# Low one-hots made ahead and kept in DRAM, edge groups summed in pairs, and a packed ring of codes in a graph network kernel

### Which function is being tuned?

```python
# x (6250, 256), src/dst (100000,), dst sorted, edge_attr (100000, 64)
ei   = concatenate([x[src], edge_attr], -1)
core = maximum(ei @ W1 + b1, 0) @ W2 + b2
msg  = sigmoid(ei @ Wg + bg) * core
agg  = segment_sum(msg, dst)                  # "the edge stage"
x    = layernorm(x + layernorm(agg + x) * gamma + beta)
for _ in range(2):                            # "the two hops", with self loops and degree norms
    h = segment_sum(h[row] * norm, col)       # h starts as x
x    = layernorm(x + log_softmax(h @ W.T + b))
```

### Which lines change?

Pairs now begin with group 0. In each of the first 75 groups VectorE makes four low one-hots (300 of the 479) into one room of two halves, at the end of its list for the group, after a wait until those of the group before are stored; SyncE stores them in DRAM with two transfers behind the load of edge attributes. In the first hop a ring of five slots (four low one-hots each) is filled from DRAM, the first five loads by SyncE, the others by ScalarE between its evacuations. The codes lie packed in one room, so that more of them are ahead; each is made as soon as TensorE has read what it overwrites. Two sets of semaphores become one, without other effect.

```diff
-CODES = 5
+LATE_LOWS = 10
-CODES_AHEAD = CODES - 2
+LOWS, LOW_SLOTS, LOW_GROUPS, LOW_BEHIND = 4, 5, 75, 7
...
-        paired = range(begins[0], 2 * PAIRED)
+        paired = range(0, 2 * PAIRED)
...
+            def store_lows(n):
+                if 0 <= n < LOW_GROUPS:
+                    sp.wait_ge(S["low_made"], n + 1)
+                    for half in range(2):
+                        sp.dma_start(lows_saved[n, :, LOWS // 2 * P * half:LOWS // 2 * P * (half + 1)],
+                                     low_new[half].rearrange("p j n -> p (j n)")).then_inc(S["low_kept"], 16)
+            def load_edges_in_order(first, last):
+                for i in range(first, last):
+                    for s in range(2):
+                        load_ea(i, s)
+                        store_lows(2 * i + s - LOW_BEHIND)
...
+        def load_lows(engine, n):
+            engine.dma_start(low_back[n % LOW_SLOTS].rearrange("p j n -> p (j n)"), lows_saved[n]).then_inc(
+                S[f"low_back{n % LOW_SLOTS}"], 16)
...  (TensorE, build)
+                    if a < SAVED and a % LOWS == 0:
+                        pe.wait_ge(S[f"low_back{a // LOWS % LOW_SLOTS}"], 16 * (a // LOWS // LOW_SLOTS + 1))
...  (ScalarE, hops)
                     evacuate(e)
+                    while in_order and lows_called < LOW_GROUPS and (
+                            LOWS * (lows_called - LOW_SLOTS + 1) + 1 <= tile_entries[e][-1] + 1):
+                        load_lows(act, lows_called)
+                        lows_called += 1
...  (VectorE)
+            def make_lows(turn, s, g):
+                if g >= LOW_GROUPS:
+                    return
+                wait_count(dve, S["low_kept"], 2 * 16 * g)
+                for j in range(LOWS):
+                    n = plan.tile(LOWS * g + j)
+                    last = nc.vector.tensor_scalar(low_new[j // 2][:, j % 2, :], wide[:, 0:P], low_c[:, n:n + 1], None,
+                                                   ALU.is_equal)
+                last.then_inc(S["low_made"], 1)
...
                 at_group(lower_msg(1), i, s, 0)
+                at_group(make_lows, i, s, 0)
...
-                wait_count(dve, S["built"], a - CODES + 2)
-                nc.vector.tensor_scalar(low[:, :], wide[:, 0:P], low_c[:, n:n + 1], None, ALU.is_equal)
+                wait_count(dve, S["built"], code_after[a])
+                if a >= SAVED:
+                    nc.vector.tensor_scalar(low, wide[:, 0:P], low_c[:, n:n + 1], None, ALU.is_equal)
```

More of the change, by code:

```diff
@@ L223, in gnn_kernel @@
     w_l_saved = nc.dram_tensor("w_l_saved", (P, KC * H), F32, kind="Internal").ap()
+    lows_saved = nc.dram_tensor("lows_saved", (LOW_GROUPS, P, LOWS * P), F16, kind="Internal").ap()
     counts_saved = nc.dram_tensor("counts_saved", (NM - BLOCKS, P, NB, P), F16, kind="Internal").ap()
@@ L292, in gnn_kernel @@
                 ("last_scale", "last_mean", "last_less", "last_shift", "less_top", "sums", "lse")))
-        NODE_AT, CODES_AT, CODE_ROOM = 102016, 102784, 1824
+        NODE_AT, CODES_AT = 102016, 102784
         assert 91712 + STEP * HP * 4 <= 99968 and NODE_AT + 608 + 8 * CHUNK <= CODES_AT and KC == 2
         assert EDGE_AT + NB * PITCH * 2 <= NODE_AT and LAST_AT + 16384 <= CODES_AT + 1568
-        codes_at = [CODES_AT + CODE_ROOM * n for n in range(CODES)]
-        codes = [at(f"codes{n}", where, [P, NB * WIDEST], F16) for n, where in enumerate(codes_at)]
-        low_hot = [at(f"low_hot{n}", where + 1568, [P, P], F16) for n, where in enumerate(codes_at)]
+        SAVED = LOWS * LOW_GROUPS
+        CODE_ROOM = 110624 - CODES_AT
+        codes, code_after, code_at = [], [], []
+        for a in range(NA):
+            columns = NB * plan.unit(entry_of[a])[2]
+            size = (2 * columns + 31) // 32 * 32
+            first = code_at[-1][1] if a else 0
+            if first + size > CODE_ROOM:
+                first = 0
+            over = [b for b in range(a) if code_at[b][0] < first + size and first < code_at[b][1]]
+            lows = a - LATE_LOWS + 2 if a >= SAVED else 0
+            code_after.append(max([b + 1 for b in over] + [lows, code_after[-1] if a else 0]))
+            code_at.append((first, first + size))
+            codes.append(at(f"codes{a}", CODES_AT + first, [P, columns], F16))
+        low_new = [at(f"low_new{half}", where, [P, LOWS // 2, P], F16) for half, where in enumerate((112256, 119168))]
+        low_back_at = [124160 + 1024 * n for n in range(3)] + [110624 + 1024 * n for n in range(2)]
+        low_back = [at(f"low_back{n}", where, [P, LOWS, P], F16) for n, where in enumerate(low_back_at)]
+        low_hot = [at(f"low_hot{n}", 124160 + 256 * n, [P, P], F16) for n in range(LATE_LOWS)]
+        far_low = at("far_low", 110624, [P, P], F16)
+        assert LOW_GROUPS % LOW_SLOTS == 0 and 256 * LATE_LOWS <= 3072 and SAVED < NA
         carry = at("carry", 115072, [P, 2, CARRIES, NB], F16)
@@ L302, in gnn_kernel @@
         code_base_i = code_base.bitcast(I32)
-        assert 2 * NB * WIDEST <= 1568 and 256 + 1568 <= CODE_ROOM and CODES_AT + CODES * CODE_ROOM <= 112800
+        assert 112256 + 512 <= 112800
         assert 99904 + 5 * ROW <= 112800 and 112800 + 4 * NE <= 115072
@@ L397, in gnn_kernel @@
         slow_begun part_free
-        codes_ready column_cleared built strip_ready evac_done column_added
+        codes_ready low_made low_kept column_cleared built strip_ready evac_done column_added
         far_signed far_free far_ready far_spread far_hot far_gathered far_copied
@@ L403, in gnn_kernel @@
         for c in range(NC):
-            S[f"x_loaded{c}"] = sem(f"x_loaded{c}")
-            S[f"x3_moved{c}"] = sem(f"x3_moved{c}")
+            S[f"x_moved{c}"] = sem(f"x_moved{c}")
             S[f"scaled{c}"] = sem(f"scaled{c}")
@@ L414, in gnn_kernel @@
                 S[f"h{k}_gathered{n}"] = sem(f"h{k}_gathered{n}")
+        for n in range(LOW_SLOTS):
+            S[f"low_back{n}"] = sem(f"low_back{n}")
         for j in range(BLOCKS):
@@ L506, in chunk_copies, with first_copies @@
             return len(chunk_pieces(c))
+        def first_copies(c):
+            return 2 if c == 0 else chunk_copies(c)
         complete = [2 * math.ceil((math.ceil(E * math.sqrt(P * CHUNK * (c + 1) / N) / GROUP) + MARGIN) / 2)
@@ L656, in codes_of, with low_of @@
         def codes_of(a):
-            return codes[a % CODES], low_hot[a % CODES], NB * plan.unit(entry_of[a])[2]
+            return codes[a], low_of(a), NB * plan.unit(entry_of[a])[2]
+        def low_of(a):
+            if a >= SAVED:
+                return low_hot[a % LATE_LOWS][:, :]
+            return low_back[a // LOWS % LOW_SLOTS][:, a % LOWS, :]
         def carry_of(e):
@@ L687, in load_x @@
                 for rows, parts_of, tiles in chunk_pieces(c):
-                    sp.dma_start(agg[parts_of, tiles, 0:H], by_block(x, rows)).then_inc(S[f"x_loaded{c}"], 16)
-            sp.dma_start(agg[:, 0:FIRST_TILES, 0:H], by_block(x, slice(0, P * FIRST_TILES))).then_inc(S["x_loaded0"], 16)
+                    sp.dma_start(agg[parts_of, tiles, 0:H], by_block(x, rows)).then_inc(S[f"x_moved{c}"], 16)
+            sp.dma_start(agg[:, 0:FIRST_TILES, 0:H], by_block(x, slice(0, P * FIRST_TILES))).then_inc(S["x_moved0"], 16)
             sp.dma_start(agg[:, FIRST_TILES:CHUNK, 0:H], by_block(x, slice(P * FIRST_TILES, P * CHUNK))).then_inc(
-                S["x_loaded0"], 16)
+                S["x_moved0"], 16)
             pairs = 2 * GROUP
@@ L711, in load_rows_again @@
                 for rows, parts_of, tiles in chunk_pieces(c):
-                    sp.dma_start(x3[parts_of, tiles, :], by_block(x, rows)).then_inc(S[f"x3_moved{c}"], 16)
+                    sp.dma_start(x3[parts_of, tiles, :], by_block(x, rows)).then_inc(S[f"x_moved{c}"], 16)
             def load_ea(i, s):
@@ L739, in keep_x3 @@
                 sp.dma_start(by_block(x3_saved, whole_rows(c)), x3[:, CHUNK * c:CHUNK * (c + 1), :]).then_inc(
-                    S[f"x3_moved{c}"], 16)
+                    S[f"x_moved{c}"], 16)
             def load_edges(first, last):
@@ L754, in _ @@
                     if turn in x3_at:
-                        load_edges(first, turn)
+                        load_edges_in_order(first, turn)
                         first = turn
@@ L765, in _ @@
                                 store_parts(c)
-                load_edges(first, R - 1)
+                load_edges_in_order(first, R - 1)
                 for s in range(2):
                     load_ea(R - 1, s)
+                sp.wait_ge(S["low_kept"], 2 * 16 * LOW_GROUPS)
+                for n in range(3):
+                    load_lows(sp, n)
                 for c in range(EARLY, NC):
                     keep_x3(c)
+                for n in range(3, LOW_SLOTS):
+                    load_lows(sp, n)
                 for c in range(EARLY, NC):
@@ L796, in load_x3 @@
                 c = LAST[q]
-                sp.wait_ge(S[f"x3_moved{c}"], 16 * (chunk_copies(c) + KEPT))
```

(44 more changed lines are left out.)

### What did one profiled run look like?

How to read it: one execution, slowest core, us unless ns; L and a number is a source line. 1 busy time by engine, 2 the same in 40 slices (tenths; PEclk the granted TensorE clock), 3 DMA queues, 4 the chain that set the end, 5 groups by cost and what they waited for, 6 DMA issues and landing times. The chain is left out here.

```text
span 2556.6 us, 47659 instructions
## 1 busy us (share of the span) xinstructions
PE 2317.2 (91%) x15657; PEld 1795.2 (70%) x15657; DVE 1978.4 (77%) x4764; ACT 1636.6 (64%) x3134; POOL 1417.6 (55%) x1427
## 2 busy tenths in 40 slices
PE   8889999999999999999999956899999898988954
PEld 4489999999999999989988851455544444445533
DVE  5768888888989889989989998987776752435545
ACT  2178888888888898988988863645766630203214
POOL 0055666666555565656555512666655526666663
PEclk9999999999999999999999986999999999999987
DMA  6366666656555566556655522454556255565542
GB/s 230 125 198 188 190 202 194 187 173 181 169 177 176 172 191 185 170 180 182 182 169 176 173 72 92 123 146 133 143 142 170 83 170 192 178 208 195 166 132 91
DMA packets 276202, 422.36 MB, mean 165 GB/s; under 512 B 127666, under 2 KB 198596, under 8 KB 273908
## 3 DMA queue, kind: packets, MB, share of 16 engines
q0 software_dynamic: 90368, 281.11, 36.6%
q1 hardware_dynamic: 170076, 116.99, 15.3%
q10 hardware_dynamic: 15512, 21.17, 2.4%
HBM read 354.78 MB, written 64.37 MB: 164 GB/s over the span
## 5 line engine op out<-in xcount | busy, mean ns | idle before, releaser
L870 POOL DMA_INDIRECT gathered<-p_table,src_t x784 | 783.4, 999 | 636.9 <-issue 288.5
L870 POOL DMA_INDIRECT gathered<-hop_table,src_t x576 | 592.8, 1029 | 444.3 <-issue 147.6
L1039 PE MATMUL banks<-w_hi,hidden_hi 128*128 128x256 f32 x1568 | 463.8, 296 | 13.4 <-ACT banks L1420 8.7
L1039 PE MATMUL banks<-w_lo,hidden_hi 128*128 128x256 f32 x1568 | 443.0, 283 | 0.0
L1039 PE MATMUL banks<-w_hi,hidden_lo 128*128 128x256 f32 x1568 | 442.5, 282 | 0.0
L1535 ACT CAST counts<-banks 128x686 f32 (+3 forms) x382 | 295.4, 773 | 186.2 <-PE banks L1104 67.4
L1413 ACT CAST msg_hi<-room 128x512 fp32r<-128x512 f32 x392 | 242.3, 618 | 148.3 <-DVE room L1915 132.5
L1915 DVE TENSOR_TENSOR room<-banks,gate 128x512 f32<-128x512 f32 x392 | 269.8, 688 | 68.8 <-issue 50.6
L1101 PE MATMUL banks<-codes,low_hot 128*128 128x343 f16 (+3 forms) x958 | 242.4, 337 | 84.2 <-DVE codes L2140 49.8
L1039 PEld LDWEIGHTS banks<-w_hi,hidden_hi 128*128 128x128 f32 x1568 | 298.3, 190 | 25.2 <-issue 15.9
L1903 DVE SCALAR_TENSOR_TENSOR hidden_lo<-banks,hidden_hi 128x512 fp32r<-128x512 f32 x392 | 266.6, 685 | 47.1 <-ACT hidden_hi L1406 37.8
(11 more groups left out here) (222 smaller groups left out, 4996.6 us busy)
## 6 DMA issues: line engine op xcount, KB each, us to landing
ea<-in_edge_attr SPq DMA_DIRECT2D x196, 128.0 KB
counts_saved<-counts SPq DMA_DIRECT2D x16, 1568.0 KB
ring<-counts_saved SPq DMA_DIRECT2D x16, 1568.0 KB
gathered<-p_table,src_t POOLq DMA_INDIRECT x784
p_table<-p_t ACTq DMA_DIRECT2D x48, 256.0 KB, 2.0
gathered<-hop_table,src_t POOLq DMA_INDIRECT x576
hop_table<-parts SPq DMA_DIRECT2D x10, 896.0 KB
x_saved<-x_room SPq DMA_DIRECT2D x7, 896.0 KB
```

What stands on the lines that cost most here:

```text
L870: pool.indirect_dma_start(out=rows[:, n % slots, j, :], out_offset=None, in_=table[:, :], in_offset=bass.IndirectOffsetOnAxis(ap=src_t[:, ...
L1039: last = nc.tensor.matmul(banks[:, 4 + half, j % 2 * H:(j % 2 + 1) * H], lhs, rhs, start=False, stop=n == len(products) - 1, skip_group_ch ...
```

### How long did it take before?

| | |
|---|---|
| time, median of 3 runs | 2548.79 us (2546.46 to 2551.58) |
| the profiled execution's own time | 2558.49 us |
| its span | 2556.6 us |
| TensorE busy (matmul) | 2317.2 us, 91% |
| VectorE busy | 1978.4 us, 77% |
| ScalarE busy | 1636.6 us, 64% |
| GpSimd busy | 1417.6 us, 55% |
| mean granted TensorE clock | 0.962 |

### What was expected?

The prediction took TensorE to bound the edge stage and VectorE the first hop. It summed +37 us (75 groups at 0.5 us) and -25 us to +12 us, 2560 us, 8 times in 10 between 2512 and 2595.

### Faster or slower?

Change in run time: +4.8%.

The changed kernel takes 2676.18 us (median of 10 runs, 2658.9 to 2688.59) against 2552.46 us (10 runs) before: a ratio of 1.0484, 95% interval 1.0455 to 1.0512, so 124 us slower. The profiled execution of it took 2661.99 us, near its fastest, so its trace shows a little less than the median loss: a span of 2660.2 us beside 2556.6 us.

What follows compares the result with a forecast made beforehand.

Steps and rivals of the forecast that it cites:

- +37 us in the edge stage: Edge stage: 75 groups, each charged 0.5 us for VectorE's later message, cost 37 us.
- -25 us in the first hop: First hop: of the 36 us of low one-hots on VectorE's chain, 25 us are gained, as other engines and loads bind next.
- TensorE runs without gaps, so a saved window add gains nothing: Edge stage: TensorE has no gaps, so a window add saved on VectorE gains nothing there.
- VectorE would wait about 0.9 us for the landing: Edge stage: VectorE ends its list at 303.0, the stores land near 303.9, so it waits about 0.9 us before its one-hots.
- priced at 2.0 us after the issue: Edge stage: a store to DRAM lands about 2.0 us after its issue, so near 303.9.
- Groups without an add win 0.9 us back, an overrun crosses two groups, so 0.5 us a group: Edge stage: groups without a window add regain about 0.9 us, an overrun crosses two groups of TensorE's order; charge 0.5 us each.
- half a microsecond to be spare: Edge stage: ScalarE's seed ends at 308.6, TensorE's core product needs it at 309.1, leaving half a microsecond.
- overrun of 1.1 us: Edge stage: a message 1.6 us later overruns the half microsecond to spare before TensorE's core product by 1.1 us.
- 36 us of low one-hots: First hop, 1536 to 1700 us: VectorE is the bound and low one-hots hold 21.7% of that chain, 36 us.
- The strongest counter-case: Edge stage: stores land before VectorE asks, or its lag is absorbed; only the hop's gain is left, about 2522 us; faster 0.44.

### Why was the prediction wrong: the direction and the path of the wait held, its cost was sized at under a third?

The prediction was slower by 12 us (2560 us, 2512 to 2595), from +37 us in the edge stage and -25 us in the first hop. Measured were +124 us: slower, but outside the range. The direction was barely forecast (0.50 slower against 0.44 faster), and the +12 us was the difference of two terms that both came out mis-sized: about +119 us in the edge stage and -13 us (-20 in the one pair of traces) in the hop.

**The main cause.** In nearly every one of the first 75 groups (67 waits) VectorE waits for the two DMA stores of the low one-hots of the group before, because both groups use one room; the stores are issued only behind the load of edge attributes that TensorE's transpose releases. TensorE is then held by VectorE, which comes late with the message that frees the next PSUM bank. The waits are 111.7 us in all; from group 10 to group 75 the stretch grew from 441.5 to 548.7 us. With a second room for the one-hots, and everything else as it was, the kernel took 2551.2 us; with the stores issued one group earlier 2549.1 us; the changed kernel took 2676.2 us, the kernel before 2552 to 2557 us.

**"TensorE runs without gaps, so a saved window add gains nothing": right.** With the pairs alone the kernel took 2558.1 us, ratio 1.0005 [0.9993, 1.0018] to before.

**"VectorE would wait about 0.9 us for the landing": the path was right, the size wrong.** The landing was priced at 2.0 us after the issue, from stores of another queue in another stage. In the edge stage the landing took a median of 3.5 us after the second store's issue (groups 8 to 71, last arrival at the stores' semaphore less the issue), and the wait was 1.5 us a group, in turns 2.1 and 0.8 us. By the Trainium skill, page "DMA: Bandwidth & Descriptors", section "Anatomy of one DMA — SWDGE (gpsimd) path", a transfer (there one issued by GpSimd) has a nearly fixed cost of about 2.0 us, mostly the receipt of the write; estimated from that page, a store of 64 KB would land after some 2.2 us. The landings here ran from 1.55 to 5.7 us, so the page's figure lies within them but well under their median, and the measurement decides.

**"Groups without an add win 0.9 us back, an overrun crosses two groups, so 0.5 us a group": wrong, and it made the miss large.** It took half a microsecond to be spare before TensorE is held, and halved what was above it. The traces show a plain balance instead. Before, VectorE had (441.5 - 392.15) / 65 = 0.76 us of idle time a group. With the change it got 1.49 us of waiting for stores and 0.51 us more work (one-hots of 0.76 us, half a window add less, some messages slower), 2.00 us in all: its other idle time fell to 0.40 us, and the group became (548.7 - 441.5) / 65 = 1.65 us longer. With the stores issued one group earlier it got 0.35 us more work, its idle time fell to 0.49 us, and the group took 0.07 us longer. With the stores earlier and no pairs in the first 78 groups it got 1.45 us more work, its idle time fell to 0.35 us, and the group took 1.05 us longer. So 0.3 to 0.4 us of VectorE's idle time a group took up part of what was added, and all above that was paid in full. Even with the right landing the charge as argued would have been too small: the wait of 0.9 becomes 2.4 us (more than the 1.5 us measured), the overrun 2.6 us, less the 0.9 us of every second group and halved about 1.1 us, or 80 us where the trace shows 119 us. Worked out in the same way, the prediction's own overrun of 1.1 us gives 0.3 us; no row gives the 0.5 us that was charged.

**"The hop gains 25 us": right in kind, too large.** From the first code to the last build the two profiled kernels without the hop's change took 517.0 and 506.9 us, the four with it 495 to 503 us: about 13 us less on average. (VectorE made 551 low one-hots and 551 codes in this hop before, not 479; 300 of the 551 low one-hots moved.) VectorE did leave the path: TensorE's waits for codes fell as shown here, in the first hop of the kernel before and of the changed one with the stores issued one group earlier (what waited for what: total us, times, longest).

```profile
PE banks L1101 <- DVE codes L2140: 49.8, 46, 25.5
PE banks L1101 <- ACT counts L1535: 23.3, 22, 3.8
```
```profile
PE banks L1155 <- DVE codes L2212: 33.5, 7, 25.3
PE banks L1155 <- ACT counts L1589: 24.3, 30, 3.3
```

Without the first wait of 25 us, which is the start of the hop in both, codes cost 24 us before and 8 us after: 16 us won. TensorE's other waits for its next build did not fall. Those for ScalarE's evacuations are 23 and 24 us here, 13 us in the kernel with the pairs alone, whose hop is the old one, and 24 to 29 us in the four kernels with the change; those that the profile puts down to no cause rise from 5 and 8 us to between 9 and 17 us. That fits the small gain from taking 36 us of low one-hots off VectorE's chain; no run separates these parts.

**The strongest counter-case, 2522 us "if the stores land before VectorE asks for them"**: with the wait taken away the kernel took 2549 to 2551 us, as about 5 to 8 us of the edge stage remain and the hop gave about 13 us rather than 25.

### What carries over to other kernels?

A buffer that is written again in every step and emptied by DMA in between needs either a second room or its transfer issued as soon as it is written; count from the instruction that lets the transfer be issued to its landing, under the load of that very stage, and not from a transfer elsewhere in the profile. Where an engine beside the bound is 89% busy, do not take all its idle time as free: here about half of it, 0.3 to 0.4 us of a 6.8 us group, could take up added work or waiting, and each tenth above that came out on the bound engine in full. Work moved from one stage to another is worth only the path that it leaves, up to the next wait there.

### What did the runs show of the hardware that was not expected?

The landing of the same 64 KB store comes in two sizes, and they go with what the DMA engines are doing. With the stores issued one group earlier and no pairs in the first 78 groups, 44 of 64 groups had their stores landed 1.55 us after the second issue on average; in the changed kernel 62 of 64 took 3.7 us on average. The DMA packets of the trace show the difference: in the first 1.5 us behind the issue, the gathers' queue kept the 16 DMA engines busy 11% of the time in the quick ones and 51% in the slow ones. The other 20 groups of the first kernel landed after 2.9 us on average, at 58%. It isn't the load of attributes just ahead in the same queue: with the stores issued 2 us behind that load and the pairs kept, the median landing was still 3.4 us. No run changes the gathers alone, so the cause is not shown. The Trainium skill, page "DMA: Bandwidth & Descriptors", section "Latency and other measured facts", gives 0.2 us for an access to HBM on average and 2 us at high load, and says that a lighter load makes the fixed cost smaller; the traces agree in direction, and don't tell whether HBM or the engines' queues is the place.

Instructions of VectorE were slow beside GpSimd's adds, and hardly beside its gathers. Four low one-hots in a row took 0.74 us in most groups of the kernels with the pairs, and up to 1.75 us in some. With the stores issued one group earlier and no pairs in the first 78 groups their median was 1.21 us. There 202 of the 300 one-hots ran beside a GpSimd instruction, at 394 ns on average against 245 ns without: 84 beside an add alone at 507 ns, 8 beside an add and a gather at 779 ns, and 110 beside a gather alone at only 280 ns. The low parts of the messages show it too: from 150 to 790 us of the span 39 of them ran beside such an add (and a gather) at 1320 ns on average, 129 beside gathers alone at 691 ns. With the stores one group earlier and the pairs kept, 271 of the 300 one-hots also ran beside GpSimd, but only 6 of them beside an add, and took 269 ns. So what differs is how often the 49 adds meet these instructions; no run moves the adds, so this is read from the traces and not tested.
